# Two steps reordered at the start of a sparse graph-attention kernel: first statistics against a wait for weights, and a small product against three transposes

### Which function is being tuned?

```python
def reference(x, adj, W, a, x2, v):               # x (4096, 512), 8 heads of 64
    h = relu(layernorm(x))
    hp = einsum('nd,hdf->hnf', h, W)
    f_src = einsum('hnf,hf->hn', hp, a[:, :F])
    f_dst = einsum('hnf,hf->hn', hp, a[:, F:])
    e = leaky_relu(f_src[:, :, None] + f_dst[:, None, :], 0.2)
    att = softmax(where(adj > 0, e, -9e15))
    x = x + elu(einsum('hij,hjf->hif', att, hp))  # heads side by side
    h = relu(layernorm(x))
    q, k, vv = heads(h) * 64 ** -0.5, heads(x2), heads(v)
    s = where(adj > 0, q @ k.T, -9e15)
    return x + (softmax(s) @ vv)                  # heads side by side
```

### What was edited?

VectorE's program takes the statistics and offsets of chunk 0 ahead of its wait for the weights and attention vectors and the forming of `ablk`. TensorE's program names `project_a` after the transposes of tiles 0, 1 and 2 of chunk 0 instead of ahead of them; it so becomes the fourth step of the ring `tr`. ScalarE's copy of `wa` moves from before the loop over chunks to behind the copy of the first transposed tile.

```diff
@@ TensorE
                 pe.wait_ge(sets, 7)
-                project_a()
                 for q in range(NCHUNK):
@@
                     if q == 4:
                         strip_masks(0, 1)
+                    if q == 0:
+                        project_a()
                     transpose_h(q, 3)
@@ VectorE
                 dve.tensor_copy(rec[:, 2 * S:2 * S + 1], const("rowp1"))
+                node_statistics(0)
+                node_offset(0)
                 dve.wait_ge(wt_in, 32)
                 dve.tensor_tensor(ablk[:].rearrange("p k (s h) -> p k s h", s=2),
...
                                   ALU.mult).then_inc(ablk_done, 1)
-                node_statistics(0)
-                node_offset(0)
                 scan_mask(0)
@@ ScalarE
                 make_mask(0)
-                act.wait_ge(done["wa"], 1)
-                tr.read(copy(wa[:, :, 0:2 * H], tr.bank(("wa", 0))[:, 0:ND * 2 * H].rearrange("p (c m) -> p c m", c=ND)),
-                        ("wa", 0))
                 for q in range(NCHUNK):
                     if q + 1 < NCHUNK:
                         node_rstd(q + 1)
                     for j in range(CH):
                         keep_hT(q, j)
+                        if q == 0 and j == 0:
+                            act.wait_ge(done["wa"], 1)
+                            tr.read(copy(wa[:, :, 0:2 * H],
+                                         tr.bank(("wa", 0))[:, 0:ND * 2 * H].rearrange("p (c m) -> p c m", c=ND)),
+                                    ("wa", 0))
```

### What does the profiler show before the change?

One profiled execution on the slowest core, in us unless ns is written; L12 is line 12 of the kernel. 1 busy time (PEld: TensorE's weight loads), 2 busy tenths in 40 slices (PEclk: granted clock), 3 DMA queues, 4 the chain that ended last, 5 costly groups with the idle time before them and its releaser, 6 DMA issues.

```text
span 379.1 us, 7104 instructions; the slowest of 8 cores (351.1 to 379.1 us)
## 1 busy us (share of the span) xinstructions
PE 223.2 (59%) x2345; PEld 175.7 (46%) x2345; DVE 152.8 (40%) x484; ACT 140.0 (37%) x266; POOL 82.0 (22%) x93
## 2 busy tenths in 40 slices
PE   0361773688801387700358749879679957886610
PEld 0361552466500276400247736767458845665410
DVE  0328535433076510038657257511455241265510
ACT  1071963288720223051054135521534344432110
POOL 2000010000055035542214300254220222302110
PEclk9999988769955568975555888978889998999665
DMA  7985599497348396879827811457984197911000
GB/s 176 305 296 222 137 302 244 143 282 274 118 96 220 86 329 170 246 210 288 277 70 201 273 35 30 138 165 176 313 276 140 7 327 236 322 58 57 30 28 5
DMA packets 25096, 69.28 MB, mean 183 GB/s; under 512 B 6368, under 2 KB 6368, under 8 KB 23520
## 3 DMA queue, kind: packets, MB, share of 16 engines
q1 hardware_dynamic: 16032, 36.99, 31.5%
q0 software_dynamic: 9024, 31.79, 28.2%
HBM read 59.07 MB, written 9.70 MB: 181 GB/s over the span
## 4 chain that ended last, share of the span: by engine, by line
PE 44%; DVE 24%; issue 13%; ACT 9%; DMA 3%; DVEq 1%; another core or an unknown queue 1%; ACTq 0%; SPq 0%; POOLq 0%
PE psum L480 11%; PE psum L338 8%; PE psum L493 5%; DVE nth L842 4%; PE psum L377 4%; DVE stx L932 4%; DMA acol_sb<-in_acol 3%; PE psum L522 3%; ACT aggT L1224 2%; PE psum L532 2%; PE psum L542 2%; PE psum L370 2%; PE psum L362 1%; ACT mask L1260 1%; PE psum L552 1%
## 5 line engine op out<-in xcount | busy, mean ns | idle before, releaser
L338 PE MATMUL psum<-cst,kvr 128*128 128x128 f32 x256 | 46.3, 317 | 20.4 <-ACT aggT L1224 14.5
L1224 ACT ACTIVATE aggT<-psum 128x512 f32<-128x512 f32 (+2 forms) x68 | 38.7, 574 | 37.7 <-PE psum L480 31.1
L480 PE MATMUL psum<-a,xl 128*128 128x112 f32 (+1 forms) x288 | 44.9, 325 | 7.2 <-ACT aggT L1224 3.7
L338 PEld LDWEIGHTS psum<-cst,kvr 128*128 128x128 f32 x256 | 33.3, 163 | 31.8 <-issue 31.3
L480 PEld LDWEIGHTS psum<-a,xl 128*128 128x128 f32 x288 | 42.9, 235 | 8.9 <-issue 8.6
L788 POOL DMA_INDIRECT kvr<-in_kv,idx x32 | 30.0, 939 | 67.7 <-DMA kvr<-in_kv,idx 36.9
L776 POOL DMA_INDIRECT xl<-htab,idx x36 | 34.0, 945 | 48.8 <-PE psum L480 41.3
L1224 ACT ACTIVATE kT<-psum 128x512 f32<-128x512 f32 x36 | 21.1, 596 | 24.1 <-PE psum L338 22.0
L1240 ACT ACTIVATE kvr<-kvr,nbx,rstdx 128x512 f32<-128x512 f32 x32 | 25.8, 814 | 2.2 <-DVE nbx L942 2.2
L522 PE MATMUL psum<-kT,q_blk 128*32 128x128 f32 x288 | 16.7, 306 | 9.7 <-ACT kT L1224 8.0
L493 PE MATMUL psum<-aggT,w_sb 128*64 128x128 f32 x256 | 18.0, 299 | 6.1 <-ACT aggT L1224 3.9
(11 more groups left out here) (169 smaller groups left out, 375.9 us busy)
## 6 DMA issues: line engine op xcount, KB each, us to landing
kvr<-in_x SPq DMA_DIRECT2D x8, 1024.0 KB, 10.1
htab<-kvr SPq DMA_DIRECT2D x8, 1024.0 KB, 7.2
adjb<-in_kv SPq DMA_DIRECT2D x8, 1024.0 KB
adjb<-in_adj SPq DMA_DIRECT2D x3, 2048.0 KB, 16.0
kvr<-in_adj SPq DMA_DIRECT2D x1, 2048.0 KB, 14.4
kvr<-in_wt SPq DMA_DIRECT2D x1, 1024.0 KB, 11.8
w_sb<-in_w SPq DMA_DIRECT2D x1, 1024.0 KB, 7.8
cst<-in_consts SPq DMA_DIRECT2D x1, 592.0 KB, 4.7
```

Source lines behind the costliest of these rows:

```text
L338: last = pe.transpose(bank[:, c * P:(c + 1) * P], of(c), ident)
L480: last = pe.matmul(agg[n % 2][:, c * P:c * P + w_], xl[:, g, c * P:(c + 1) * P], a0[:, g, :, 0:NB[g]], start=True, stop=True)
L1224: return act.activation(to, of, ACT.Copy)
```

### How long did it take before?

| | |
|---|---|
| time, median of three runs | 381.38 us (380.17 to 386.3) |
| span of the profiled execution, slowest core (core 1) | 379.1 us |
| spans of the eight cores | 351.1 to 379.1 us |
| PE (TensorE matmul) busy | 223.2 us, 59% |
| DVE (VectorE) busy | 152.8 us, 40% |
| ACT (ScalarE) busy | 140.0 us, 37% |
| first load of x (chunk 0) issued, core 1 | 1.50 us |
| chain that ended last: DMA of `acol_sb` | 3% |

### What happened to the run time?

Slower: a run takes 2.6% more time than it did.

| | before | changed |
|---|---|---|
| time, median of six runs each | 382.12 us (380.17 to 386.3) | 390.02 us (385.81 to 392.16) |
| ratio to before, with 95% interval | 1 | 1.0261 (1.0173 to 1.0348) |
| span of the profiled execution, slowest core | 379.1 us (core 1) | 383.9 us (core 4) |
| start of the set-1 mask (end of the pass over x), median of the eight cores | 103.1 us | 109.7 us |
| median core of the faster die, median over runs | 354.9 us (13 runs, beside the first experiments) | 360.7 us (6 runs) |

The change costs 7.9 us by the medians, 6.6 to 13.3 us by the interval; it is slower, but whether by more than 2% the interval leaves open. The ratio is formed only from runs in which neither die was in a slower state that the chip has, so it is not the quotient of the two medians (1.021).

What follows compares the result with a forecast made beforehand. The first 45 us were taken as bound by waits in turn on loads and single engines, TensorE nearly idle. 5.5 us late less 0.7 gained is 4.8; 381.4 + 4.8 - 0.3 = 385.9 us, range 382.3 to 389.5.

Steps and rivals of the forecast that it cites:

- The front gains only 0.7 us, since the mask waits for its 2 MB load: Chunk 0: statistics and normalisation move up about 4 us, but the mask's load lands at 21.66 us, against 22.34: gain 0.7.
- The product waits for the first tile copy, takes 6.98 us there, and makes ScalarE 5.5 us late on chunk 1: Behind the scan: product waits for ScalarE's copy ending at 35.90 us; ScalarE waits until near 43.0, chunk 1 5.5 us later.
- The last term of the sum: TensorE at the late product: running without a pause there may save some tenths, put at 0.3 us.
- TensorE come out of the product faster: TensorE at the late product: the gain of some tenths, put at 0.3 us, from running there without a pause.
- No load behind the stall gives the time back: Pipeline of chunks to the gathers: the engines feed each other, so no load gives back the 4.8 us of lateness.
- the start of the sum: Whole kernel: the 381.4 us to which the forecast added its loss and from which it took its saving.
- The prediction's slow end: Whole kernel: stall costs the full 7.0 us, mask gains nothing, later gathers slip another 1 us: 389.5 us.

Runs made afterwards that it cites:

- the first experiments: Three kernels against the one before (382.96 us): VectorE's reordering alone, 381.46 us; the product's move alone, 390.81 us; both with the product in its own bank, 383.86 us.
- this half alone: Kernel before with only chunk 0's statistics and offsets put ahead of VectorE's wait for the attention vectors; product unmoved: 381.46 us against 382.96, ratio 0.9977.

### Why was the prediction wrong?

The main cause of the measured outcome: moved behind three transposes, the small product takes the fourth place in a ring of three PSUM banks, so it waits for the reader of the first bank. That reader, ScalarE, gets to it only after the adjacency scan, because its program first needs chunk 1's statistics, which VectorE takes behind the scan. The product starts at 34.2 us instead of 15.7 (slowest cores) and the pipeline of chunks ends its pass over x 6.6 us later. The ends of the two dies then move by nearly as much, 5.8 and 5.7 us by their median cores. With the same orders and the product in a bank outside the ring the time was 383.86 us against 382.96 for the kernel before; the changed kernel took 390.02 us against 382.12.

The prediction was 385.9 us, no change beyond 2%, in a range of 382.3 to 389.5 us; measured were 390.02 us, 2.6% slower (1.7% to 3.5%), outside the range. Step by step:

- **The front gains only 0.7 us, since the mask waits for its 2 MB load: right.** Statistics and normalisation moved up by some 4 us and the mask then waited 2.5 us for the load on the slowest core, 2.5 to 4.1 us on the eight. The first tile copy came 0.9 us earlier on the median core; with this half alone the ratio was 0.9977 (0.9923 to 1.0032).
- **The product waits for the first tile copy, takes 6.98 us there, and makes ScalarE 5.5 us late on chunk 1: right.** It took 6.98 us from 34.21 us; the step from the tile copy to the first normalisation of chunk 1 went from 2.4 to 8.0 us on the median core, 5.6 us. Keeping ScalarE busy for as long in the kernel before, with nothing moved, gave 391.2 us against 385.3.
- **The last term of the sum, "TensorE running without a pause there may save some tenths, which I put at 0.3", a gain behind the late product: this step failed, in size and in sign.** TensorE had its own queue there: the fourth transpose (1.09 us), the sum over chunk 0 (1.94 us) and chunk 1's first transpose (1.12 us). Before, the first two ran at 36 to 39 us, ahead of ScalarE's last copies of chunk 0, and delayed nothing. Now they stand between the late product and the scores. Nor did TensorE run without a pause: the new order also gave the fourth transpose the bank of the second tile, and it idled 1.68 us until ScalarE had copied that. The step from normalisation to scores grew from 3.8 to 5.4 us: a cost of 1.6 us in place of a gain of 0.3. I followed ScalarE alone through the stall and did not place TensorE's next instructions, and the banks that they take, behind it; the timeline before had them. With ScalarE's wait for the product moved behind its third tile copy, the 1.68 us were gone, and the scores began 11.5 us behind the first tile copy, for 13.3 in the changed kernel and 6.2 before.
- **Nor did TensorE come out of the product faster.** The transpose and the sum behind it took 1.09 and 1.94 us, as at 36 to 39 us before, after 8.5 us of idling.
- **No load behind the stall gives the time back: right in the pass over x, with 0.4 us more lost.** Computing the product twice put 6.8 us more into the stall and moved the end of the pass by 6.4 us and the end of the faster die by 7.1 us.

With the measured terms the sum is 381.4 - 0.9 + 5.6 + 1.6 + 0.4 = 388.1 us. Of the 1.9 us from there to 390.0, the start of the sum is 0.7: the six runs measured with the changed kernel put the kernel before at 382.12 us. The traces name nothing for the other 1.2 us. The median core moved by 5.8 us on the faster die and by 5.7 us on the slower one (376.0 to 381.7, medians over the same runs). The slowest core moved by 7.9 us, with an interval from 6.6 us up, and scatters from 385.81 to 392.16 us within one kernel. Whether this microsecond is more than that scatter stays open; no run here isolates it. The prediction's slow end has a slip of 0.1 us: its terms add up to 389.4, not 389.5.

The Trainium skill, page "TensorE: Matmul & The Clock Gate", section "Architectural detail: the array is 16× 32×32, not 1× 128×128", says that ScalarE's and VectorE's queues are strict first-in, first-out. The trace agrees: with chunk 1's offsets ready at 35.6 us, ScalarE stood 7.22 us idle behind its wait for the product.

### What carries over to other kernels?

Moving a step that takes a buffer from a ring moves more than its place in time: count which reader frees its new buffer, and ask when that reader runs, not when the data are ready. The steps behind it change banks, and with them readers, too. A small result that is needed once is better given a bank of its own. When a step becomes late, follow every engine that stands behind it: what used to run in the idle time of the other engine is now queued behind the stall, and mending one engine's wait leaves the other's.

### What did the runs show of the hardware?

TensorE did the same work at two speeds while the profile showed a granted clock of 1.00, that of the 2.4 GHz level, in both stretches. In the changed kernel, slowest core, the 32 sum matmuls took 1.94 us at 43.88 us and 1.08 us at 50.82 us:

```profile
43.88 1.94 PE L377 MATMUL psum<-kvr,share 128*32 128x128 f32 x32
...
50.82 1.08 PE L377 MATMUL psum<-kvr,share 128*32 128x128 f32 x32
```

and the stretches around them (windows of that core: us, busy time and count of PE, PEld, DVE, ACT, POOL, granted clock, DMA share, GB/s):

```profile
34.00:41.00 7.00, 6.79 (x32) 6.83 (x32) 4.85 (x23) 0.06 (x1) 0.00 (x0) 1.00 0.00 1
43.00:46.00 3.00, 3.00 (x37) 2.19 (x38) 0.00 (x0) 2.99 (x6) 0.00 (x0) 1.00 0.02 5
50.00:53.00 3.00, 2.49 (x46) 2.03 (x46) 1.32 (x7) 3.00 (x6) 0.00 (x0) 1.00 0.92 173
```

That the slow stretch ran at the lower level is shown by the kernel with the product in its own bank. On its core 0 the granted clock was 0.50, the 1.2 GHz level, from 33 to 36 us, and the fourth transpose and the sum took the same 1.09 and 1.94 us there:

```profile
14.02 2.79 PE L339 MATMUL psum<-cst,kvr 128*128 128x128 f32 x12 [14.02 <-ACT kvr L1242]
16.61 3.73 PE L348 MATMUL psum<-ablk,kvr 128*128 128x16 f32 x32
33.54 1.09 PE L339 MATMUL psum<-cst,kvr 128*128 128x128 f32 x4 [13.19 <-ACT aggT L1226]
34.55 1.94 PE L378 MATMUL psum<-kvr,share 128*32 128x128 f32 x32
```

So in the stretches before 50 us shown here, durations tell the speed, and a granted clock of 1.00 does not.

I had expected the late product to bring TensorE up to speed for what follows. It did not: the 32 matmuls of 16 columns took 218 ns each on average, and in the kernel that computes the product twice 64 of them in a row took 216 ns each (13.81 us). The next four transposes took 1.09 us in both, for 0.64 us later on. With its own bank, the product began directly behind 2.79 us of transposes, and there it did speed up on three of the eight cores: it took 3.73, 3.84 and 4.09 us, for 6.85 us on the other five. No run here shows what sets these cores apart.

The Trainium skill, page "TensorE: Matmul & The Clock Gate", section "What's actually happening", says that "the default state is throttled, and activity releases the throttle". The traces agree in part: the product sped up behind transposes on three cores, but alone it was counted busy for 6.98 us, and for 13.81 us with the doubled one, and came out no faster.
